# Channels of q and k ordered by dimension and head in the scratch of an attention and mixture-of-experts kernel

## What was changed

The columns of the q and k weights are put in another order on the host: within each block of 128 channels (8 heads) channel (head, dimension) moves to (dimension, head). In the scratch the block is the outer index and the high or low part the next one, so that a row of (part, dimension) holds its 8 heads behind one another, and the rows of the high part and of the low part follow each other. One load then brings 32 rows, high and low of one head of each pair, where two loads brought 16 each; the third 16 rows keep a load of their own. So each group takes 8 loads of q and 4 of k in place of 12 and 6. Since the heads of group 0 no longer lie in the first 64 partitions, the first stores carry all 128, and the placing matrix has 128 rows.

```diff
--- before.py
+++ after.py
@@ -328,7 +328,7 @@
 def build(nc, x_in, w1_in, b1c_in, b1v_in, w2_in, gate_in, ebias_in, w_in, ident_in, masks_in,
           spread_in, place_in, out):
 
-    qk_dram = nc.dram_tensor("qk_scratch", (2, 2, D, S), F32, kind="Internal").ap()
+    qk_dram = nc.dram_tensor("qk_scratch", (2, 2, 2, P, S), F32, kind="Internal").ap()
 
     with ExitStack() as es:
         def sb(name, shape, dt=F32):
@@ -375,8 +375,8 @@
         hh, hl = (ks[:, H - HG + 2 * part:H - HG + 2 * part + 2].rearrange("p b (c n) -> p b c n", c=KC)
                   for part in range(2))
 
-        place_stage = stage[0:HG * DH, 1, 0:2 * PLACES * P]
-        place_flat = ks[0:HG * DH, H - 2:H].rearrange("p h n -> p (h n)")[:, 0:2 * PLACES * P]
+        place_stage = stage[:, 1, 0:2 * PLACES * P]
+        place_flat = ks[:, H - 2:H].rearrange("p h n -> p (h n)")[:, 0:2 * PLACES * P]
         place = place_flat.rearrange("p (a m) -> p a m", m=P)
         vs = sb("v", [P, NBLK, H * VW + SLOT - VW + 1])
         pt = sb("probs", [P, PROBS, HG, TILE])
@@ -467,7 +467,7 @@
             return [m for m in range(n) if ORDER[m][1] == ORDER[n][1]]
 
         last_use = {w: max(n for n, (w_, _) in enumerate(ORDER) if w_ == w) for w in range(NW)}
-        LOADS = 3 * 2 * (NT + 1) * 16
+        LOADS = 2 * 2 * (NT + 1) * 16
         FILLS = 6
         STORED = [16 * 2 * QK_FIRST, 16 * 2 * len(QK_ORDER)]
 
@@ -504,26 +504,25 @@
                 sp.dma_start(spread_stage, spread_in).then_inc(s_mask, 16)
 
 
-                skip = HG * DH
-
                 def store_qk(n):
                     t, c = QK_ORDER[n]
                     sp.wait_ge(s_ql, n + 1)
-                    r = skip if n < QK_FIRST else 0
                     for part, src in enumerate(qk):
-                        sp.dma_start(qk_dram[c // 2, part, c % 2 * P + r:(c % 2 + 1) * P, t * TILE:(t + 1) * TILE],
-                                     src[r:, c // 2, t * TILE:(t + 1) * TILE].bitcast(F32)).then_inc(s_qkst, 16)
+                        sp.dma_start(qk_dram[c // 2, c % 2, part, :, t * TILE:(t + 1) * TILE],
+                                     src[:, c // 2, t * TILE:(t + 1) * TILE].bitcast(F32)).then_inc(s_qkst, 16)
 
                 def load_stacks(g):
 
                     sp.wait_ge(s_qkst, STORED[g > 1])
                     sp.wait_ge(s_fill, FILLS * g)
-                    for which, order in ((0, (0, 1, 0)), (1, (0, 0, 1))):
-                        for par in range(2):
-                            for row, part in enumerate(order):
-                                src = qk_dram[which, part, g * HG * DH:(g + 1) * HG * DH].rearrange(
-                                    "(a b d) n -> b d a n", b=2, d=DH)[par]
-                                rows = slice(par * BAND + row * DH, par * BAND + (row + 1) * DH)
+                    own = slice(g % 2 * HG * S, (g % 2 + 1) * HG * S)
+                    for which, blocks in ((0, ((0, 0, 2), (2, 0, 1))), (1, ((0, 0, 1), (1, 0, 2)))):
+                        both = qk_dram[which, g // 2].rearrange("q (d h) n -> (q d) (h n)", h=2 * HG)[:, own].rearrange(
+                            "r (a b n) -> r b a n", b=2, n=S)
+                        for row, part, count in blocks:
+                            for par in range(2):
+                                src = both[part * DH:(part + count) * DH, par]
+                                rows = slice(par * BAND + row * DH, par * BAND + (row + count) * DH)
                                 if which:
                                     sp.dma_start(ks[rows, g * HG + par:(g + 1) * HG:2].bitcast(F32), src
                                                  ).then_inc(s_ld[g - 1], 16)
@@ -1046,7 +1045,6 @@
 
                 def place_stacks(t):
 
-                    rows = slice(0, HG * DH)
                     pe.wait_ge(s_ql, 2 * t + 2)
                     for i, (which, _) in enumerate(places()):
                         m = t * PLACES + i
@@ -1055,7 +1053,7 @@
                             pe.wait_ge(s_pd if before % 2 else s_pa, before // 2 + 1)
                         for part in range(2):
                             last = pe.matmul(ps[:, PLACE_BANKS[m % len(PLACE_BANKS)]], place[:, 2 * i + part],
-                                             qk[part][rows, which, t * TILE:(t + 1) * TILE], start=part == 0,
+                                             qk[part][:, which, t * TILE:(t + 1) * TILE], start=part == 0,
                                              stop=part == 1)
                         last.then_inc(s_pl, 1)
 
@@ -1246,6 +1244,11 @@
     b1 = np.asarray(L0_attn_b1).reshape(H, 3, DH).transpose(1, 0, 2).reshape(3 * D)
 
 
+    by_head = np.arange(2 * D).reshape(4, 2 * HG, DH).swapaxes(1, 2).reshape(2 * D)
+    order = np.concatenate([by_head, np.arange(2 * D, 3 * D)])
+    w1, b1 = w1[:, order], b1[order]
+
+
     w2 = np.zeros((H, SLOT, D), np.float32)
     w2[:, :DH] = np.asarray(L0_attn_W2).reshape(H, DH, D)
     w2[0, DH] = np.asarray(L0_attn_b2)
@@ -1253,10 +1256,10 @@
     routed = weights(L0_ffn_w_gate, L0_ffn_w_up, L0_ffn_w_down)
     i = np.arange(P)
 
-    to = np.zeros((HG * DH, 2 * PLACES, P), np.float32)
+    to = np.zeros((P, 2 * PLACES, P), np.float32)
     for hd in range(HG):
         for row in range(ROWS):
-            src, dst = hd * DH + row % DH, hd % 2 * BAND + row
+            src, dst = row % DH * 2 * HG + hd, hd % 2 * BAND + row
             to[src, 2 * (hd // 2) + (0, 1, 0)[row // DH], dst] = 1.0
             to[src, 2 * (PAIRS + hd) + (0, 0, 1)[row // DH], dst] = 1.0
     ones = np.stack([(i // BAND == par) & (i % BAND >= ROWS) for par in range(2)], axis=1).astype(np.float32)
```

## What the kernel has to compute

```python
x = x + layernorm(attn(layernorm(x)))        # 16 heads of 16 channels, causal
x = x + layernorm(ffn(layernorm(x)))         # 16 experts, 8 chosen for each token, and a shared one

def attn(x):
    q, k, v = split((x @ W1 + b1) by head)   # S = 1024, head dim 16
    w = softmax(causal(q @ k.T / 4))
    return (w @ v) @ W2 + b2

def ffn(x):
    scores = sigmoid(x @ gate_w.T)           # the top 8 by scores + bias, normalised, times 2.826
    y = sum_e combine[e] * ((silu(x @ w_gate[e].T) * (x @ w_up[e].T)) @ w_down[e].T)
    return y + the same form with the shared weights, unweighted
```

## Where the time went without the edit

| what | value |
|---|---|
| median of 3 runs | 542.01 us (541.86 to 551.62) |
| profiled execution, its own time | 543.2 us |
| its span, slowest core / the cores | 541.1 us / 533.4 to 541.1 us |
| TensorE (PE) busy | 494.9 us, 91% |
| VectorE (DVE) busy | 357.6 us, 66% |
| ScalarE (ACT) busy | 202.0 us, 37% |
| GpSimd (POOL) busy | 193.1 us, 36% |
| moved by DMA | 26.13 MB in 14716 packets |
| loads into q_stack / into k_stack | 36 of 64 KB / 18 of 128 KB |
| stores to the scratch | 8 of 128 KB, then 8 of 256 KB |
| chain that ended last, by engine | PE 80%, DVE 8%, DMA 4%, ACT 3%, POOL 2%, issue 2% |

### One profiled run, no edit

One profiled execution on the slowest core, in us unless ns is written; L12 is line 12 of the kernel. 1 busy time (PEld: TensorE's weight loads), 2 busy tenths in 40 slices (PEclk: granted clock), 3 DMA queues, 4 the chain that ended last, 5 costly groups with the idle time before them and its releaser, 6 DMA issues.

```text
span 541.1 us, 7823 instructions; the slowest of 8 cores (533.4 to 541.1 us)
## 1 busy us (share of the span) xinstructions
PE 494.9 (91%) x2940; PEld 393.6 (73%) x2940; DVE 357.6 (66%) x714; ACT 202.0 (37%) x365; POOL 193.1 (36%) x231
## 2 busy tenths in 40 slices
PE   0689896999899989999999999999999999999992
PEld 0469674576666745479778888888888888888881
DVE  3548983459986694355949765766657666576666
ACT  2632133755455558732323232232322323223233
POOL 3996112033232153131305874235542355410002
PEclk9989797999999999999999999999999999999997
DMA  6149794001100020300000321111011110000002
GB/s 181 24 85 225 160 135 124 1 4 35 31 2 3 2 60 3 119 2 1 2 0 2 117 68 50 58 59 59 6 54 60 58 59 0 1 2 0 1 0 78
DMA packets 14716, 26.13 MB, mean 48 GB/s; under 512 B 6188, under 2 KB 8888, under 8 KB 14680
## 3 DMA queue, kind: packets, MB, share of 16 engines
q1 hardware_dynamic: 12968, 24.52, 17.6%
q10 hardware_dynamic: 432, 0.92, 0.5%
q0 software_dynamic: 1280, 0.21, 0.5%
HBM read 21.14 MB, written 4.19 MB: 47 GB/s over the span
## 4 chain that ended last, share of the span: by engine, by line
PE 80%; DVE 8%; DMA 4%; ACT 3%; POOL 2%; issue 2%; ACTq 0%; POOLq 0%
PE banks L274 56%; PE banks L1079 13%; PE banks L1176 6%; DMA q_stack<-neg_max 2%; DVE max L856 2%; PE banks L1081 2%; DMA x<-in_x 2%; ACT probs L988 1%; PE banks L1057 1%; POOL q_stack L629 1%; PE banks L1029 1%; DVE probs L802 1%; ACT normed L317 1%; DVE norm_x_stats L747 0%; DVE norm_y_stats L295 0%
## 5 line engine op out<-in xcount | busy, mean ns | idle before, releaser
L274 PE MATMUL banks<-xT_hi,k_stack 128*128 128x512 f32 x544 | 176.7, 396 | 1.1 <-issue 0.8
L274 PEld LDWEIGHTS banks<-xT_hi,k_stack 128*128 128x128 f32 x544 | 102.3, 188 | 24.8 <-issue 1.7
L856 DVE TENSOR_REDUCE max<-banks 128x1 f32<-128x512 f32 (+3 forms) x160 | 94.1, 628 | 37.0 <-PE banks L1081 25.7
L988 ACT ACTIVATE probs<-banks 128x512 f32<-128x512 f32 (+2 forms) x160 | 82.5, 560 | 84.0 <-PE banks L1081 63.6
L274 PE MATMUL banks<-xT_lo,k_stack 128*128 128x512 f32 x272 | 107.5, 395 | 0.0
L274 PEld LDWEIGHTS banks<-k_stack 128*128 128x128 f32 x816 | 101.9, 190 | 4.3 <-DVE k_stack L786 0.9
L274 PE MATMUL banks<-k_stack 128*128 128x256 f32 x816 | 103.2, 283 | 0.8 <-DVE k_stack L786 0.7
L1010 ACT ACTIVATE probs<-banks 128x512 f32<-128x512 f32 x68 | 40.7, 600 | 162.3 <-PE banks L274 162.2
L780 DVE SCALAR_TENSOR_TENSOR probs<-probs,banks 128x512 f32<-128x512 f32 x68 | 46.7, 687 | 81.9 <-ACT probs L1010 81.9
L644 POOL TENSOR_TENSOR k_stack<-w_stage,one 128x512 fp32r<-128x512 f32 x39 | 45.0, 1155 | 113.8 <-PE banks L274 113.8
L1079 PE MATMUL banks<-q_stack,k_stack 128*128 128x512 f32 (+2 forms) x192 | 70.3, 412 | 7.8 <-DMA q_stack<-neg_max 6.3
(11 more groups left out here) (118 smaller groups left out, 465.0 us busy)
## 6 DMA issues: line engine op xcount, KB each, us to landing
w_stage<-in_w SPq DMA_DIRECT2D x17, 768.0 KB, 4.4
q_stack<-qk_scratch SPq DMA_DIRECT2D x36, 64.0 KB, 3.2
k_stack<-qk_scratch SPq DMA_DIRECT2D x18, 128.0 KB, 5.8
x<-in_x SPq DMA_DIRECT2D x2, 512.0 KB, 9.6
qk_scratch<-qk_hi SPq DMA_DIRECT2D x4, 256.0 KB, 6.2
qk_scratch<-qk_lo SPq DMA_DIRECT2D x4, 256.0 KB, 6.2
out<-x SPq DMA_DIRECT2D x4, 256.0 KB, 2.2
w_stage<-in_w ACTq DMA_DIRECT2D x1, 768.0 KB, 6.7
```

The costliest lines, as they stand in the source:

```text
L274: last = pe.matmul(out, a(c), b(c), start=(c == 0 and n == 0), stop=(c == chunks - 1 and n == 2))
L856: dve.tensor_reduce(m[:, par[0]:par[-1] + 1, pr, i % SUB], heads(step, par, 0, seen(n, i, part)), AX.X, ALU.max).then_inc(s_mx, 1)
L988: act.activation(pt[:, key % PROBS, 2 * pr + par[0]:2 * pr + par[-1] + 1, 0:w], heads(step, par, wide - w, wide), ACT.Exp, scale=float(DH) ...
```

## Timing with the edit

Change in run time: -0.6%.

The changed kernel takes 539.25 us (median of 15 runs, 537.42 to 570.71) against 542.29 us of the kernel before, timed beside it on the same chip. The ratio is 0.994, 95% interval 0.9921 to 0.9959: 3.0 us less, a small gain that stands clear of the noise. In a few executions some cores run at a lower clock, which makes the longest times; the ratios leave these executions out. The profiled execution took 539.14 us with a span of 537.1 us on core 0, its slowest; before it was 541.1 us on core 1.

What follows compares the result with a forecast made beforehand. Between 57 and 87 us it saw TensorE held by row maxima queued among stack loads. It summed 4 x 0.8 + 3 x 0.2 to some 3.5 us less, kept through the expert stage: 538.5 us, between 533.5 and 542.8.

Steps and rivals of the forecast that it cites:

- Where the kernel was bound there: Between 57 and 87 us: TensorE does not set the pace by its own work; row maxima queue among second stack loads.
- Issuing: Second stack loads on SyncE: 24 transfers at 0.45 us an issue take about 11 us, against 18.75 us for 36.
- The DMA engines' time: Second stack loads: same bytes in fewer transfers; engines fill from the start, winning about 3.5 us of idle time.
- the idle quarter of the engines: From 56 to 70 us the DMA engines idle a quarter of the 14 us, worth about 3.5 us.
- The second maxima, 3 to 5 us earlier: Row maxima of the second half land 3 to 5 us earlier, removing most of 4.1 us of idle TensorE.
- The prediction's strongest way to a slower kernel: Denser queue catches the first half's maxima, 8.79 in place of 3.88 us, second wait kept: about 546 us.
- the second wait: Wait for the second half's row maxima, 8.79 us to the last transfer; kept in the slower case.
- 4 x 0.8 + 3 x 0.2: Gain from 4.1 us of idle TensorE and at most 3 us of slow clock: some 3.5 us less.
- Larger early stores: First eight stores, twice as large, may delay the first stack loads by a microsecond or two; TensorE needs them much later.
- The placing products of 128 rows: Placing products contract 128 rows in place of 64, in the same number of columns; that costs nothing.
- the gain of the attention stayed to the end: The expert stage behind is bound by TensorE, so the some 3.5 us stay to the end: 538.5 us.

## Review

### Why the prediction was right, and which of its steps were not

**The main cause.** The change makes the kernel 3.0 us faster (ratio 0.994, interval 0.9921 to 0.9959) because a stack load of 32 rows takes less issuing and less DMA time than two of 16, which moves the loads out of the way of small transfers of row maxima for which TensorE waits. Three runs show it. With the merging alone undone and the new order, the larger early stores and the larger placing matrix kept, the kernel took 542.42 us, a ratio of 0.9975 to the kernel before (0.9945 to 1.0006): no gain clear of the noise is left, though a part of it is not ruled out. With merged loads and the small early stores and the small placing matrix of before it took 538.33 us (0.992): the gain needs neither of them. And with the 16-row loads of the kernel before merely held back until the maxima have landed, it took 536.91 us, 5.8 us less than before: the collisions cost more than the change gives back.

**Where in the kernel it shows.** TensorE runs the same products in the same order in all these kernels, so the stretch with the loads and the maxima can be timed by its products. It took 52.9 us on the slowest core before and 49.0 on the slowest after, nearly the whole difference of their spans, 541.1 and 537.1 us. As the mean of the eight cores it took 48.2 us before and 46.9 after, 50.6 with the loads split again and 43.9 in the kernel before with the loads held. On two of the eight cores it was longer after than before in these executions, by 1.6 and 2.7 us. The change shortens the worst core more than the mean, and the time is that of the worst.

**Where the kernel was bound there.** The prediction said that TensorE does not set the pace between 57 and 87 us but waits for transfers of row maxima behind the stack loads. That held. It waited 6.3 us for them on the slowest core. With the loads held back it waited for them on no core: from 77 to 87 us, where the slowest core had been busy 5.88 of 10 us, it was busy 9.65.

**Issuing.** It said that 24 issues take about 11 us in place of 18.75. Measured were 11.1 us on six cores, where the queue ran freely, and 13.05 us on the slowest.

**The DMA engines' time: wrong.** It took the engine time for the same bytes as unchanged and looked for the gain in the idle quarter of the engines alone. That quarter was hardly used on the slowest core: the DMA share from 56 to 70 us is 0.79 there, after 0.75. What fell is the engine time. By the packets in the traces, the second stack loads took 21.4 us of every engine on the slowest core before and 15.6 us on the slowest after; as the mean of the eight cores 19.8 and 15.5 us, and 20.3 with the loads split again in the new layout.

**The second maxima, 3 to 5 us earlier: right in size, not in way.** On the slowest cores they landed 86.08 - 82.00 = 4.1 us earlier. But only 1.3 of these come from the transfer itself, 7.50 in place of 8.79 us. The other 2.8 us lie before it: they were sent at 73.0 in place of 75.8 us. The trace puts this on the maxima of the first half, which met fewer loads on that core. There the second loads started at 60.03 in place of 57.22 us, and from 56 to 70 us the granted clock stayed at 1.00, where it had shown 0.76 in a stretch with a wait. So the size came out by luck. That core is one of eight, and which core is the slowest differs between executions.

**The other side.** The prediction's strongest way to a slower kernel was that the denser queue catches the maxima of the first half as it had caught the second's, with the second wait kept, for 546 us. Half of this happened. On six cores the first maxima fell into the loads; the transfer took 5.21 us on one of them and TensorE waited 2.6 to 4.7 us on these six. But the second wait was not kept: the quicker loads had landed by then. A core that had up to two waits now has one: the change trades one wait for another and does not end the waiting. The sum of the prediction had the second wait shrink and no first wait grow. Its terms, 4 x 0.8 + 3 x 0.2, make 3.8 and not the 3.5 us that it goes on with; that 3.0 were measured rests on a balance that it did not draw.

**What was added: not at no cost, and not without a gain.** Larger early stores were to hold the first stack loads back by a microsecond or two, at no cost. The first loads started at 38.17 in place of 36.61 us, as foreseen. But with the loads split and the larger stores kept, the second loads started at 56.2 to 62.5 us, where they had started at 57.2 to 59.4, and the stretch with the maxima took 50.6 us on average against 48.2 before. The traces thus point to a cost of the larger stores that merged loads hide; in the time nothing of it shows (542.42 us). The placing products of 128 rows were to cost nothing. The traces show a gain: with 64 rows the granted clock fell to its lower level for a while behind them on 17 of 32 cores, which took 1.4 to 1.6 us more for the same products, and with 128 rows on none of 32. The kernels with 128 rows have the larger stores as well, so the rows as the cause are not shown; and the slowest core of the profiled execution before had no such drop, so that the difference of the slowest cores does not come from there. The expert stage behind took 310.7 us after and 310.6 before, so that the gain of the attention stayed to the end, as foreseen.

**What stays open.** With the loads held apart from the maxima in both kernels, the changed one took 538.54 us and the one before 536.91. The trace puts this on the next small transfers, row sums and their inverses, which meet an expert load that leaves 4 us earlier. Holding that load until the sums had landed cut VectorE's wait for them from 5.2 to 6.4 us to 2.3 to 4.0, but the time stayed at 538.61 us, with TensorE waiting up to 3.4 us for the inverses instead. That this is all of the 1.6 us is read from traces, not shown by a run. In the stretch with the maxima itself the distance is 2.4 us, 46.4 against 43.9 as means of the cores; a part of it is made up earlier, where the kernel before loses 1.4 to 1.6 us to the lower clock on seven of eight cores.

### What to carry to other kernels

When a bulk load is off the critical path, look at which few-kilobyte transfers share its engines and who waits for them: here 4 KB transfers that land in 1.8 us at the median took up to 9 us behind loads, and holding the loads back was worth twice what quickening them was. A quicker load lets the next one out earlier, so follow the queue to the next small transfer before counting the gain. And read a multi-core kernel core by core: the slowest core's trace showed one mechanism, six of the others another. Where the order of products is fixed, time the same products in both kernels: that parts the stretch that changed from the one that only started at another time.

### What was not expected of the hardware

A load of 32 rows takes less engine time than two of 16 with the same bytes, although the contiguous runs are 2 and 4 KB in both. From 70 to 77 us six cores of the kernel before were full, with 124 to 147 GB/s at a share of 1.08 to 1.11; the two cores of the changed kernel on which the expert load had not begun, or had just begun at 76.6 us, reached 184 GB/s at 1.04 and 197 at 1.06. Crowding adds to it: the packets of the same 3.1 MB of second stack loads took 19.8 us of every engine with 16 rows and 15.5 with two thirds of the rows in loads of 32, and with the loads held back until the maxima had landed 16.2 and 14.1 us (means of eight cores).

A store whose destination had an outermost dimension of 2 ran at a DMA share of 0.14 and 53 GB/s and made the kernel 563.33 us; cut into two stores of 64 rows, with nothing else changed, it was 538.33 us. The Trainium skill, page "DMA: Bandwidth & Descriptors", section "Why a DMA increments its semaphore by 16 and not by 1", says that the number of engines a transfer uses is the largest up to 16 that divides the slowest dimension of both sides. The trace agrees: a dimension of 2 gives two engines by it, and 0.14 of 16 is 2.2.
